# Image stage loads released by matmuls and squares, with stores begun by GpSimd, and the maxima over partitions turned through TensorE

**Profile.** How to read it: one execution, slowest core, us unless ns; L and a number is a source line. 1 busy time by engine, 2 the same in 40 slices (tenths; PEclk the granted TensorE clock), 3 DMA queues, 4 the chain that set the end, 5 groups by cost and what they waited for, 6 DMA issues and landing times. The chain is left out here.

```text
span 1885.9 us, 35809 instructions
## 1 busy us (share of the span) xinstructions
PE 1402.9 (74%) x10613; PEld 1052.2 (56%) x10613; DVE 1423.2 (75%) x3028; ACT 1267.6 (67%) x3048; POOL 467.1 (25%) x1040
## 2 busy tenths in 40 slices
PE   6888589999998357764444444429999968999987
PEld 6888578888887245551111111115555546888866
DVE  5777646777776368679999999978999966878761
ACT  1656444444443267779999999958999946777652
POOL 6111201111111000123333333335666610101000
PEclk9889799999999679885555555559999978999998
DMA  8667500000000122560111101113333362222210
GB/s 194 176 178 187 173 1 7 11 10 10 10 11 11 32 81 70 208 220 27 36 36 36 34 28 36 36 38 84 100 100 100 100 197 78 82 66 78 70 40 4
DMA packets 88264, 141.12 MB, mean 75 GB/s; under 512 B 12456, under 2 KB 69755, under 8 KB 88065
## 3 DMA queue, kind: packets, MB, share of 16 engines
q1 hardware_dynamic: 86049, 137.99, 25.3%
q0 software_dynamic: 1536, 1.90, 0.5%
q10 hardware_dynamic: 608, 0.31, 0.1%
HBM read 94.36 MB, written 45.80 MB: 74 GB/s over the span
## 5 line engine op out<-in xcount | busy, mean ns | idle before, releaser
L1469 PE MATMUL rw_ps<-rw_qk 32*128 32x273 bf16 x768 | 138.1, 404 | 230.8 <-DVE rw_sums L1504 139.3
L1538 ACT ACTIVATE rw_ps<-rw_ps,rw_nb 128x273 f32<-128x273 f32 x608 | 291.0, 525 | 15.3 <-POOL rw_nb L1436 14.0
L1497 DVE TENSOR_REDUCE rw_nm<-rw_ps 128x2 f32<-128x546 f32 x448 | 292.4, 697 | 10.6 <-PE rw_ps L1469 10.6
L1829 ACT ACTIVATE pr_e<-pr_ps 128x819 f32<-128x819 f32 x288 | 234.3, 855 | 32.7 <-PE pr_ps L1773 22.3
L1469 PEld LDWEIGHTS rw_ps<-rw_qk 32*128 32x128 bf16 x768 | 39.5, 99 | 329.4 <-DVE rw_sums L1504 154.4
L1905 DVE TENSOR_SCALAR pr_p<-pr_e 128x822 bf16<-128x822 f32 x288 | 177.1, 658 | 24.4 <-ACT pr_e L1829 12.6
L1538 ACT ACTIVATION_READ_ACCUMULATOR rw_ps<-rw_ps,rw_nb 128x1 f32 x608 | 164.4, 270 | 0.0
L1773 PE MATMUL pr_ps<-pr_q,raw_tiles 128*128 128x273 bf16 x864 | 151.1, 284 | 11.8 <-DMA pr_q<-kept_QK 11.3
L343 PE MATMUL im_psx<-im_weff,im_xt 120*128 120x193 f32 x784 | 143.6, 348 | 21.5 <-DMA im_xt<-in_xcol 20.8
L343 PEld LDWEIGHTS im_psx<-im_weff,im_xt 120*128 120x128 f32 x784 | 141.5, 205 | 22.3 <-DMA im_xt<-in_xcol 21.3
L1436 POOL TENSOR_TENSOR rw_nb<-rw_nm,c_sc 128x2 f32<-128x2 f32 x448 | 86.6, 195 | 268.2 <-DVE rw_nm L1497 268.2
(11 more groups left out here) (383 smaller groups left out, 3485.4 us busy)
## 6 DMA issues: line engine op xcount, KB each, us to landing
im_xt<-in_xcol SPq DMA_DIRECT2D x49, 480.0 KB, 10.8
kept_QK<-qk_qko SPq DMA_DIRECT2D x32, 411.0 KB, 2.8
rw_qk<-kept_QK SPq DMA_DIRECT2D x32, 411.0 KB
raw_tiles<-kept_QK SPq DMA_DIRECT2D x128, 51.4 KB, 1.8
pr_q<-kept_QK SPq DMA_DIRECT2D x32, 205.5 KB, 2.5
qz_yt<-kept_Y SPq DMA_DIRECT2D x32, 204.8 KB
out_hin<-kept_H SPq DMA_DIRECT2D x26, 252.0 KB, 3.2
out<-out_out SPq DMA_DIRECT2D x26, 252.0 KB, 3.1
```

Source lines behind the costliest of these rows:

```text
L1469: ins = pe.matmul(ps[:, bank + c, 0:N], qk[r, s, 0, g, t * 128:(t + 1) * 128], qk[r, s, 1, g, 0:N], start=True, stop=True)
L1497: v.tensor_reduce(nm[:, s, columns(pair)], ps[:, bank:bank + w, 0:N], AX.X, ALU.max, negate=True).then_inc(maxed, 1)
L1538: ins = act.activation(scores, scores, ACT.Exp, bias=nb[:, s, i:i + 1], scale=alpha, accum_out=zz[s][:, i:i + 1])
L1829: act.activation(e[:, w % 3, :, 0:N], ps[:, 3 * at:3 * at + 3, 0:N], ACT.Exp, scale=alpha).then_inc(exp_done[at], 1)
```

**Timings so far.**

| What | Value |
|---|---|
| time, median of 3 runs (lowest to highest) | 1889.09 us (1887.15 to 1891.93) |
| profiled execution: time / span | 1887.69 us / 1885.9 us |
| busy share of the span: PE, DVE, ACT, POOL | 74%, 75%, 67%, 25% |
| image: matmuls of the first and of the last step begin | 35.20 us and 187.11 us |
| image: squares of tiles that wait for their load begin | 138.20, 140.43, 142.66, 144.89 us |
| scales: VectorE's wait for GpSimd's all-reduce | 1.91 us |
| scales: VectorE's wait for the bias parts' transfer | 1.96 us |
| head scales: VectorE's wait for GpSimd's all-reduce | 1.19 us |
| row stage begins / product stage begins (first DMA) | 840.81 us / 1250.34 us |

**Computes.**

```python
h_img = layernorm(patchify(shifted_concat(x), 16)) @ W + b          # 32 x 196 tokens of 192
h_txt = text_encoder_layer(emb[x_txt] + pos)                        # 32 x 77 tokens of 192
h = concatenate([h_img, h_txt], axis=1)                             # 273 tokens per sample
y = layernorm(h)
qkv = fake_quant(y) @ fake_quant(w_qkv) + b_qkv                     # fake_quant: one scale, max|x| / 127, per tensor
attn = fake_quant(softmax(fake_quant(q) @ fake_quant(k).T * hd**-0.5))
h = h + fake_quant(attn @ fake_quant(v)) @ fake_quant(w_proj) + b_proj
out = h + mixture(layernorm(h))          # class tokens through experts, the others through one GELU MLP
```

**Change tried.** In the image stage a load waits for the matmuls and the squares of its buffer in the step before, and no longer for the copies out of PSUM. GpSimd issues the stores of h and y, and SyncE the loads alone. The mean squares and the copies follow their tile by four tiles, before by six. The weights of the attention are loaded with those of the text, and their maxima are taken at the end of the text stage. A class Spread brings the per-partition maxima to all partitions by transposes on TensorE, a reduce on VectorE and transposes back; it stands in place of the three all-reduces. In the scales the parts of the bias are computed ahead of the rounding of the weights. In the qkv stage queries and keys are stored by two transfers, and the maxima of the MLP weights are taken at its end, before at the start of the row stage.

```diff
--- before.py
+++ after.py
@@ -141,7 +141,7 @@
     return pool.tensor_tensor(out, src, one.to_broadcast(list(src.shape)), ALU.mult)
 
 
-TEXT_LOADS = 9
+TEXT_LOADS = 12
 
 
 def load_text_weights(sp, T, C):
@@ -155,13 +155,44 @@
     sp.dma_start(tx["rows"][:, :, :].rearrange("p r d -> p (r d)"),
                  T["rows"][0, 0:8 * D].partition_broadcast(NTXT)).then_inc(loaded, 16)
     sp.dma_start(tx["pos"][:, :], T["pos"]).then_inc(loaded, 16)
+    sp.dma_start(C["wf"][:, :, :], T["wqkv"]).then_inc(loaded, 16)
+    sp.dma_start(C["wpf"][:, :, :], T["wproj"]).then_inc(loaded, 16)
+    sp.dma_start(C["bqkv"][:, :], T["bqkv"]).then_inc(loaded, 16)
+
+
+class Spread:
+
+    def __init__(self, m, ps, banks, n):
+        self.ps, self.banks, self.n = ps, banks, n
+        self.row, self.wide = m.sb("sp_row", [1, n]), m.sb("sp_wide", [1, n, 128])
+        self.ready, self.turned = m.sem("sp_ready"), m.sem("sp_turned")
+        self.widened, self.spread, self.taken = m.sem("sp_widened"), m.sem("sp_spread"), m.sem("sp_taken")
+
+    def by_tensor(self, pe, src, ident):
+        a, b = self.banks
+        pe.wait_ge(self.ready, 1)
+        for i in range(self.n):
+            ins = pe.transpose(self.ps[0:1, a, i * 128:(i + 1) * 128], src[:, i:i + 1], ident[:, :])
+        ins.then_inc(self.turned, 1)
+        pe.wait_ge(self.widened, 1)
+        for i in range(self.n):
+            ins = pe.transpose(self.ps[:, b, i:i + 1], self.wide[0:1, i, :], ident[0:1, 0:1])
+        ins.then_inc(self.spread, 1)
+
+    def by_vector(self, v, chain, out):
+        a, b = self.banks
+        v.wait_ge(self.turned, 1)
+        chain(v.tensor_reduce(self.row[:, :], self.ps[0:1, a, 0:self.n * 128].rearrange("o (i c) -> o i c", i=self.n), AX.X, ALU.max))
+        v.tensor_copy(self.wide[:, :, :], self.row[:, :].unsqueeze(2).to_broadcast([1, self.n, 128])).then_inc(self.widened, 1)
+        v.wait_ge(self.spread, 1)
+        v.tensor_copy(out, self.ps[:, b, 0:self.n]).then_inc(self.taken, 1)
 
 
 def image_phase(nc, T, C):
 
 
 
-    LAG = TILES - 1
+    LAG = 4
     with ExitStack() as ctx:
         m = Mem(nc, ctx, "im")
...
@@ -234,25 +266,16 @@
                 def load(it):
                     for s in range(TILES):
 
-                        sp.wait_ge(taken[s], it)
+                        if it > 0:
+                            sp.wait_ge(multiplied[s], it)
+                            sp.wait_ge(squared, (it - 1) * TILES + (s + 1))
                         sp.dma_start(xt[:, s, :, :], T["xcol"][bass.ts(it * TILES + s, KP), :]
                                      ).then_inc(x_loaded[s], 16)
-
-                def store(it):
-
-                    for t, name, done, stored in ((h, "H", h_done, h_stored), (y, "Y", y_done, y_stored)):
-                        sp.wait_ge(done, it + 1)
-                        sp.dma_start(T[name].rearrange("(b n) d -> b n d", b=B)[:, bass.ds(it * (TILES * IPT), TILES * IPT), :]
-                                     .rearrange("b (i s) d -> b i (s d)", i=IPT),
-                                     t[:, :, :].rearrange("p s d -> p (s d)")).then_inc(stored, 16)
 
                 load(0)
                 for it in range(STEPS - 1):
                     load(it + 1)
-                    if it == STEPS - 2:
-                        load_text_weights(sp, T, C)
-                    store(it)
-                store(STEPS - 1)
+                load_text_weights(sp, T, C)
                 sp.wait_ge(h_stored, 16 * STEPS)
                 sp.wait_ge(y_stored, 16 * STEPS)
 
@@ -264,13 +287,24 @@
                     pool.indirect_dma_start(out=C["emb"][:, b, :], out_offset=None, in_=T["emb"],
                                             in_offset=bass.IndirectOffsetOnAxis(ap=C["idx"][:, b:b + 1], axis=0)
                                             ).then_inc(gathered, 16)
+
+                def store(name, t, it, done, stored):
+                    pool.wait_ge(done, it + 1)
+                    pool.dma_start(T[name].rearrange("(b n) d -> b n d", b=B)[:, bass.ds(it * (TILES * IPT), TILES * IPT), :]
+                                   .rearrange("b (i s) d -> b i (s d)", i=IPT),
+                                   t[:, :, :].rearrange("p s d -> p (s d)")).then_inc(stored, 16)
+
                 for it in range(STEPS):
 
                     pool.wait_ge(var_done, it + 1)
                     pool.tensor_tensor(rstd[:, :], var[:, :], C["nhalf"][:, 0:TILES], ALU.pow).then_inc(rstd_done, 1)
+                    if it > 0:
+                        store("Y", y, it - 1, y_done, y_stored)
 
                     pool.wait_ge(hvar_done, it + 1)
                     pool.tensor_tensor(hrstd[:, :], hvar[:, :], C["nhalf"][:, 0:TILES], ALU.pow).then_inc(hrstd_done, 1)
+                    store("H", h, it, h_done, h_stored)
+                store("Y", y, STEPS - 1, y_done, y_stored)
                 pool.wait_ge(gathered, 16 * B)
 
             @block.scalar
@@ -340,7 +374,8 @@
                         pe.wait_ge(x_loaded[s], it * 16 + 16)
                         pe.wait_ge(taken[s], it)
                         for k in range(KT):
-                            pe.matmul(psx[s][:, 0:D + 1], xt[:, s, k, :], weff[:, k, :], start=(k == 0), stop=(k == KT - 1))
+                            last = pe.matmul(psx[s][:, 0:D + 1], xt[:, s, k, :], weff[:, k, :], start=(k == 0), stop=(k == KT - 1))
+                        last.then_inc(multiplied[s], 1)
                         if s >= LAG:
                             mean_square(s - LAG)
                     for s in range(TILES - LAG, TILES):
@@ -984,6 +1019,8 @@
                 chain(ve.tensor_tensor(h1n[:, :, :], h1n[:, :, :], wide(gam2), ALU.mult))
                 stored(LAST)
                 shift(LAST)
+                ve.tensor_reduce(C["wmx"][:, 1:2], C["wf"][:, :, :], AX.XY, ALU.max, apply_absolute_value=True)
+                ve.tensor_reduce(C["wmx"][:, 2:3], C["wpf"][:, :, :], AX.XY, ALU.max, apply_absolute_value=True)
                 largest(LAST)
 
 
@@ -994,18 +1031,15 @@
     sc, wint, wqk, wpi = C["sc"], C["wint"], C["wqkp"], C["wpint"]
     with ExitStack() as ctx:
         m = Mem(nc, ctx, "qs")
-        wf = m.sb("wf", [128, 2, 3 * D])
-        wpf = m.sb("wpf", [128, 2, D])
+        wf, wpf, brow, mx = C["wf"], C["wpf"], C["bqkv"], C["wmx"]
+        ps = m.ps("ps", [128, 8, 512])
+        spread = Spread(m, ps, (0, 1), 3)
         big = m.sb("big", [128, 2, 3 * D])
         bigp = m.sb("bigp", [128, 2, D])
-        brow = m.sb("brow", [1, 3 * D])
         rest = m.sb("rest", [1, 2, 3 * D])
         parts = m.sb("parts", [1, 3, 3 * D], BF16)
-        mx = m.sb("mx", [128, 3])
         gx = m.sb("gx", [128, 3])
-        loaded = m.sem("loaded")
-        mx_ready = m.sem("mx_ready")
-        gx_ready = m.sem("gx_ready")
+        wint_ready = m.sem("wint_ready")
         parts_ready = m.sem("parts_ready")
         parts_placed = m.sem("parts_placed")
         zeroed = m.sem("zeroed")
@@ -1017,9 +1051,7 @@
 
             @block.sync
             def _(sp):
-                sp.dma_start(wf[:, :, :], T["wqkv"]).then_inc(loaded, 16)
-                sp.dma_start(wpf[:, :, :], T["wproj"]).then_inc(loaded, 16)
-                sp.dma_start(brow[:, :], T["bqkv"]).then_inc(loaded, 16)
+                sp.wait_ge(wint_ready, 1)
                 sp.wait_ge(parts_ready, 1)
                 sp.dma_start(wint[D2:D2 + 3, 1, :], parts[:, :, :].rearrange("o r n -> o (r n)")).then_inc(parts_placed, 16)
                 sp.wait_ge(parts_placed, 16)
@@ -1027,8 +1059,10 @@
             @block.gpsimd
             def _(pool):
                 pool.memset(wqk[:, :, :, :], 0.0).then_inc(zeroed, 1)
-                pool.wait_ge(mx_ready, 1)
-                pool.partition_all_reduce(gx[:, :], mx[:, :], 128, RMAX).then_inc(gx_ready, 1)
+
+            @block.tensor
+            def _(pe):
+                spread.by_tensor(pe, mx, C["ident"])
 
             @block.scalar
             def _(act):
@@ -1041,28 +1075,28 @@
             @block.vector
             def _(v):
                 chain = Chain(v, vchain)
+                v.tensor_tensor(mx[:, 0:1], C["ymax_img"][:, :], C["ymax_txt"][:, :], ALU.max).then_inc(spread.ready, 1)
                 v.memset(fill[:, :], 0.0).then_inc(fill_set, 1)
                 v.wait_ge(fill_set, 1)
                 v.memset(fill[D2:D2 + 3, :], 1.0).then_inc(fill_set, 1)
-                v.wait_ge(loaded, 48)
-                v.tensor_tensor(mx[:, 0:1], C["ymax_img"][:, :], C["ymax_txt"][:, :], ALU.max)
-                v.tensor_reduce(mx[:, 1:2], wf[:, :, :], AX.XY, ALU.max, apply_absolute_value=True)
-                v.tensor_reduce(mx[:, 2:3], wpf[:, :, :], AX.XY, ALU.max, apply_absolute_value=True).then_inc(mx_ready, 1)
-                v.wait_ge(gx_ready, 1)
+                v.memset(wint[D2:128, 1, :], 0.0).then_inc(wint_ready, 1)
+                spread.by_vector(v, chain, gx[:, :])
+                v.wait_ge(spread.taken, 1)
```

(55 more changed lines are left out.)

**Forecast.** Transfers were taken to bound the image step at 22 us, VectorE close at 20.4. Gains of 20 (image stage), 5.5 (scales) and 5 (row stage) less 2 (head scales, qkv) made 28.5 us less: 1860 us, range 1848 to 1872.

**After the run.** New time over old: 0.9774, so faster.

The kernel takes 1845.61 us (1845.06 to 1846.60) where it took 1888.12; the ratio is 0.9774 (0.9756 to 0.9792), about 42 us less.

| Stretch | before, us | after, us | moved |
|---|---|---|---|
| start to the text's first matmul | 230.58 | 209.11 | -21.5 |
| from there to the text's last store of y | 418.74 | 420.02 | +1.3 |
| from there to quantize's first load (the scales) | 21.45 | 14.19 | -7.3 |
| quantize and head scales, to the qkv stage | 80.58 | 82.77 | +2.2 |
| qkv stage, to the row stage's first load | 89.46 | 78.78 | -10.7 |

What follows compares the result with a forecast made beforehand.

Steps and rivals of the forecast that it cites:

- The main cause: Image stage: loads released by matmuls and squares go out all through the step, 25.3 to 22 us, about 20 us gained.
- No store ahead of the loads: Image stage: with no store ahead of them in SyncE's queue either, loads go out all through the step; within the 20 us.
- The way to be slower that the forecast named: Image stage: GpSimd's stores and SyncE's loads share bandwidth, step stays 25.3 us, spreads and maxima cost more; 1896 us, slower 0.04.
- What bounds the step next: Image stage: VectorE 20.4 us, transfers 21.8 us (seven loads 15.6, two stores 6.2); step taken as 22 us.
- The step that failed: End of the qkv stage: moved weight maxima, before hidden behind a load, lengthen it by 1 us.
- the spread through TensorE: Head scales: counted as 1 us longer.
- the split store: Qkv stage: the split query store counted as nothing, as that stage's stores are limited by bandwidth.
- The scales: Scales: 4.45 us wait for weights goes, 1.9 us bias transfer runs beside the rounding; 5.5 us less counted.
- The spread of the maxima through TensorE: Scales: estimated cost 2.2 us, where GpSimd's all-reduce had kept VectorE waiting 1.9 us.
- The moved maxima of the MLP weights: End of the qkv stage: maxima before hidden behind a load now lengthen it by 1 us.
- The end of the row stage: End of the row stage: GpSimd's 5.90 us in the all-reduce's set-up, while others were done, goes; 5 us less.

**Why the prediction was right in direction and too small.**

The forecast was 1860 us, 1848 to 1872; the kernel takes 1845.61. It had 28.5 us of gain, the measurement has about 42. Most of what it lacked is one stage, qkv, in which queries, keys and values are made.

**The main cause was right.** About half of the gain is the image stage, 21.5 us in the traces where 20 were forecast. The six steps up to the start of the seventh alone gained 6 x 4.2 = 25 us; the stage also began 1.9 us later in the trace after, and its end took 1.6 us longer. Before, all copies out of PSUM came at the end of a step and the next loads waited for them, so that TensorE began each step with a wait of 3 to 4 us. With both of these put back, and the stores left with GpSimd, the kernel lost 24 us of its gain and the step went from 21.15 to 25.4 us. The forecast treated the early release of the loads as what breaks that loop. It does, but so does the shorter lag: with either of the two put back alone the step stayed at 21.3 to 21.4 us, and the kernel's ratio to the one before at 0.977 to 0.978.

**No store ahead of the loads.** This the forecast counted as part of the cure. With the stores on SyncE again, in one order with the loads, the kernel's ratio to the one before was 0.9771 against 0.9774, and the step 21.64 us against 21.15. In the kernel before, too, the loads went out as soon as the copies came, at 131.32 us in the step looked at, while the store ahead of them had been issued at 123.50: the copies held them, not the stores. The way to be slower that the forecast named, loads and stores taking bandwidth from each other so that the step stays at 25.3 us, did not come about.

**What bounds the step next.** Forecast was 22 us, by transfers, from loads of 480 KB that land 2.23 us apart; it is 21.15. That spacing, 220 GB/s, was no limit of the transfers: after the change they moved 234 GB/s over 100 us of that stage. VectorE, which the forecast had at 20.4 us, sets the later steps: it begins each 0.22 us after its own last instruction, 21.5 to 21.7 us after the one before, and waits once in it, 1.6 us for GpSimd. TensorE is close behind. It was busy 97 of 100 us, and at the end of four of the seven steps it waited up to 1.0 us for VectorE's sums.

**The step that failed: the qkv stage.** It was counted as 1 us longer, and it is 10.7 us shorter (89.46 to 78.78): 11.7 of the some 13 us that the forecast fell short. Two terms were missing. The first is the price that an all-reduce leaves behind it. The forecast looked at the 5.90 us that GpSimd idled ahead of the one at the end of the row stage, and not at the 9.27 us that it idled, behind the one in the head scales, ahead of its next copy; in the head scales it charged the spread through TensorE and credited nothing. That idle time lay on the path, as TensorE waited 7.4 us for GpSimd's copy for the first sample. The first store of values came 12.61 us into the stage before and 5.77 after, which is 6.8 of the 10.7 us. With the all-reduce put back in the head scales alone the kernel lost 12 us: the first store of values came 7.8 us later than with the change (13.58 against 5.77 us into the stage), and the head scales were 3.3 us longer, as the all-reduce now paid its own set-up there. The Trainium skill, page GPSIMD Engine Reference, section Instruction dispatch, tells of this set-up: the first call to a freshly loaded GpSimd kernel pays about 6 us. The traces agree for the way in, 5.7 us from the instruction that configures GpSimd to the all-reduce (1243.4 to 1249.1); the way back, from such an instruction to the copy, is longer, 9.2 us (751.9 to 761.1).

The second missing term is the split store, counted as nothing because that stage's stores were held to be limited by bandwidth. No run shows such a limit. With queries and keys in one transfer again the stage took 3.5 us more, and VectorE's waits for these stores went from 1.1 to 5.6 us in all. In the middle of the stage the DMA engines moved 247 GB/s in that run and 261 with the change, so what counted was not the bandwidth but the time at which a buffer comes free. About 1 us of the stage's gain stays unexplained.

**The smaller terms.** These are read from the two traces alone. The scales gained 7.3 us, not 5.5: the two maxima of the attention's weights, 1.34 and 0.54 us, also left the path, into a wait at the end of the text stage, and were not counted. The spread of the maxima through TensorE takes 2.9 us there (633.13 to 636.03), estimated at 2.2; in the head scales it costs 2.2 us over the all-reduce, not 1. The moved maxima of the MLP weights cost the qkv stage's end 0.7 us, as forecast about 1. The end of the row stage gave 5.6 us, forecast 5.

**What stays open.** The first image matmul began between 35.20 and 39.08 us in the profiles, with the program ahead of it unchanged, and the text stretch is 1.3 us longer after; neither was looked into.

**What to carry to other kernels.**

Where a step pauses at its start for a load, look for what the load waits for and when that comes: here either an earlier release or an earlier copy was enough, and the queue that the stores stood in was of little account. GpSimd's all-reduce had two prices, one ahead of it and one ahead of the engine's next copy, a stage later; look for both, and for who waits on either. A stage whose average rate looks like bandwidth may still wait for single buffers, and the waits of the engine that refills them tell the two apart.

**What had not been expected of the hardware.**

GpSimd's way back from an all-reduce to an ordinary tensor operation took 9.2 us and, in the run with the all-reduce put back, 10.2 us (730.1 to 740.3), against 5.5 to 5.7 us into it; a memset in between ran at once. After the row stage's all-reduce an idle time of 8.30 us was hidden: without it, the stages behind are only 0.3 us shorter.

TensorE's granted clock was lower in the steps that began after a wait for a load. In the kernel before, the matmuls of the steps from 58.60 us on, each begun after a wait of 3.3 to 3.7 us, ran at a mean of 0.87 to 0.92, between the levels of 1.2 and 2.4 GHz, and a step's 112 took 20.2 to 21.4 us; the first step's ran at 1.00 and took 18.65. After the change four of the six later steps ran at 1.00 and two at 0.92. So beside its own length the wait may have cost TensorE another 1.6 to 2.8 us a step. That the wait is what lowers the clock is not shown: with only the lag of six tiles put back, where no step waited for a load, two of the five steps looked at ran at 0.92 and 0.86.
